# The second product of the last pair of experts in three fp16 terms, with the order of the rounds rearranged

### Which function is being tuned?

```python
xn = layernorm(x)
# attention-like branch
q, k, v = split(rms_norm(xn) @ w_qkv.T); w = exp(rms_norm(k))
y = sigmoid(rms_norm(q)) * cumsum(w * v) / (cumsum(w) + 1e-6)
u, g = split(y @ w_swiglu.T)
attn = xn + (u * silu(g)) @ w_out.T
# experts: each token goes to its 2 best experts, 64 slots for each expert and group
dispatch, combine = routing(xn @ w_router)
expert_in  = einsum('gth,gtec->gech', xn, dispatch)
h          = gelu(einsum('gech,ehf->gecf', expert_in, wi))
expert_out = einsum('gecf,efh->gech', h, wo)
ffn = einsum('gech,gtec->gth', expert_out, combine)
return x + attn + ffn
```

### What was edited?

The second product of experts 6 and 7 is made from fp16 halves in three terms in rounds 1, 2 and 3 (`expert_down16`); in round 0 and for the other experts it stays in float32. The halves of `wo` are made once, in round 0's own list of calls (`round_wo`, `rest_wo`), in the room of the float32 `wi`; the halves of the hidden values are made in every later round, the high one on ScalarE (`hid_high`), the low one on VectorE (`hid_low`). The unused output of the squares (`sq`) becomes fp16. The lists of calls of all engines are rearranged, the banks are given out anew and the waits with them, round 0's overlap with round 1 has a list of its own (`round_1`), and the dummy products that keep TensorE busy in the head go from 16 to 28. The new bank numbers, the waits that follow from them, and the parts of the lists that only change order are cut below, where the text needs none of it.

```diff
+        wi_room = wi_sb[:].rearrange("p e f -> p (e f)").bitcast(F16).rearrange("p (n e k h) -> p n e k h", n=2, e=E, k=KF)
+        wo_hi, wo_lo = wi_room[:, 0], wi_room[:, 1]
...
-        sq = [sb(f"sq{g}", [P, J, 2, H]) for g in range(G)]
+        sq = [sb(f"sq{g}", [P, J, 2, H], F16) for g in range(G)]
...
+        hid_hi = [sb(f"hid_hi{i}", [P, KF, G, C], F16) for i in range(2)]
+        hid_lo = [sb(f"hid_lo{i}", [P, KF, G, C], F16) for i in range(2)]
...
-        WARM_B, WARM_N = (7, 5, 4, 6, 5, 2), (3, 3, 3, 3, 2, 2)
...
+        WARM_B, WARM_N = (5, 1, 5, 6, 4, 2, 3, 3, 4, 3, 4, 5, 6, 4), (2, 2, 2, 2, 2, 2, 2, 2, 2, 2, 2, 2, 2, 2)
...
+        DOWN16 = (6, 7)
+
+        def ring(n, e):
+            return (2 * (n - 1) + DOWN16.index(e)) % 2
...
+            def expert_down16(n, ep):
+                pe.wait_ge(hid_lo_ready[DOWN16.index(2 * ep)], n)
+                pe.wait_ge(hid_lo_ready[DOWN16.index(2 * ep + 1)], n)
+                if n == 1:
+                    pe.wait_ge(wo_lo_ready, 2)
+                pe.wait_ge(hid_ready, nth(n, E, 7))
+                for g in range(G):
+                    for k in range(KF):
+                        for i, (h_half, w_half) in enumerate(HALVES):
+                            for a in range(2):
+                                e = 2 * ep + a
+                                mm = pe.matmul(bank[EO_B[ep]][a * C:(a + 1) * C, g * H:(g + 1) * H],
+                                               (hid_hi, hid_lo)[h_half][ring(n, e)][:, k, g, :],
+                                               (wo_hi, wo_lo)[w_half][:, DOWN16.index(e), k, :],
+                                               start=(g == 0 and k == 0 and i == 0), stop=(k == KF - 1 and i == 2),
+                                               skip_group_check=True)
+                mm.then_inc(eo_done, 1)
...
                 keep_clock(4)
+                keep_clock(5)
+                keep_clock(6)
+                keep_clock(7)
                 turn_w_gate()
                 project(0, 0, 0)
                 project(0, 0, 1)
                 route(0)
                 project(0, 1, 0)
                 project(0, 0, 2)
+                keep_clock(8)
                 project(0, 1, 1)
+                keep_clock(9)
+                project(0, 0, 3)
                 project(0, 1, 2)
-                project(0, 0, 3)
                 positions(0)
-                keep_clock(5)
+                keep_clock(10)
+                keep_clock(11)
+                keep_clock(12)
                 project(0, 1, 3)
+                keep_clock(13)
...
                 expert_up(b, 6)
                 expert_down(b, 2)
                 expert_up(b, 7)
-                attention_out(b, 0)
                 project(a, 0, 0)
                 project(a, 0, 1)
                 project(a, 0, 2)
                 route(a)
+                project(a, 0, 3)
                 project(a, 1, 0)
                 swiglu(b, 1)
                 project(a, 1, 1)
-                project(a, 0, 3)
-                expert_down(b, 3)
+                expert_down16(b, 3)
                 project(a, 1, 2)
+                attention_out(b, 0)
                 positions(a)
...
                 expert_up(3, 6)
+                expert_up(3, 7)
                 expert_down(3, 2)
-                expert_up(3, 7)
                 swiglu(3, 1)
-                expert_down(3, 3)
+                expert_down16(3, 3)
                 attention_out(3, 0)
...
+            def round_wo(e):
+                act.wait_ge(wo_in, 16)
+                act.wait_ge(wi_lo_ready, E)
+                nc.scalar.activation(wo_hi[:, DOWN16.index(e)], wo_sb[:, e], ACT.Copy).then_inc(wo_hi_ready, 1)
+
+            def hid_high(n, e):
+                act.wait_ge(hid_ready, nth(n, E, e))
+                k = 2 * (n - 1) + DOWN16.index(e) - 2
+                if k >= 0:
+                    m, ep = k // 2 + 1, DOWN16[k % 2] // 2
+                    act.wait_ge(eo_done, nth(m, EP, ep))
+                nc.scalar.activation(hid_hi[ring(n, e)][:], hid[e % 4][:], ACT.Copy).then_inc(hid_hi_ready[DOWN16.index(e)], 1)
...
             def gelu(n, e):
                 act.wait_ge(hid_done, nth(n, E, e))
-                if e < 4:
-                    act.wait_ge(eo_done, EP * n)
-                else:
-                    act.wait_ge(eo_done, nth(n, EP, e // 2 - 2))
+                m, last = (n, e - 4) if e >= 4 else (n - 1, e + 4)
+                if m > 0 and last in DOWN16:
+                    act.wait_ge(hid_lo_ready[DOWN16.index(last)], m)
+                elif m >= 0:
...
                 copy_qkv(0, 0, 0)
+                copy_qkv(0, 0, 1)
                 round_wi(5)
-                copy_qkv(0, 0, 1)
                 copy_qkv(0, 1, 0)
                 exp_logits(0)
                 copy_qkv(0, 0, 2)
+                copy_qkv(0, 0, 3)
                 copy_qkv(0, 1, 1)
-                copy_qkv(0, 0, 3)
...
                 gelu(b, 6)
+                hid_high(b, 6)
                 gelu(b, 7)
+                hid_high(b, 7)
                 copy_qkv(a, 0, 0)
                 copy_qkv(a, 0, 1)
                 copy_qkv(a, 0, 2)
+                copy_qkv(a, 0, 3)
+                tanh_gate(b, 1)
                 copy_qkv(a, 1, 0)
...
+            def rest_wo(e):
+                dve.wait_ge(wo_hi_ready, RWO.index(e) + 1)
+                nc.vector.tensor_tensor(wo_lo[:, DOWN16.index(e)], wo_sb[:, e], wo_hi[:, DOWN16.index(e)],
+                                        ALU.subtract).then_inc(wo_lo_ready, 1)
+
+            def hid_low(n, e):
+                dve.wait_ge(hid_hi_ready[DOWN16.index(e)], n)
+                nc.vector.tensor_tensor(hid_lo[ring(n, e)][:], hid[e % 4][:], hid_hi[ring(n, e)][:],
+                                        ALU.subtract).then_inc(hid_lo_ready[DOWN16.index(e)], 1)
...
                 mix(b, 1)
+                hid_low(b, 7)
                 y_high(b, 1)
+                hid_low(b, 6)
                 y_low(b, 1)
...
+                y_low(3, 1)
+                hid_low(3, 6)
+                hid_low(3, 7)
                 eo_high(3, 2)
+                eo_low(3, 2)
                 gate_v(3, 1)
```

More of the change, by code:

```diff
@@ L150, in layer @@
         WT_B = (1, 2, 5, 6, 7, 4)
[L151 to L157, removed]
-        WARM_B, WARM_N = (7, 5, 4, 6, 5, 2), (3, 3, 3, 3, 2, 2)
-        ACC_B = (7, 4)
+        LOGITS_B, POS_B, GATE_B = 4, 3, 5
+        PROJ_B = ((3, 2, 7, 3), (6, 5, 7, 5))
+        TW_B, TKV_B, TQ_B = (7, 2), (4, 3), (1, 7)
+        U_B, V_B = (2, 2), (4, 4)
+        RWO = (6, 7)
+        EIN_B = ((6, 0), (5, 3))
+        HID_B = (6, 0, 2, 5, 5, 6, 5, 0)
+        EO_B = (0, 7, 1, 0)
+        WARM_B, WARM_N = (5, 1, 5, 6, 4, 2, 3, 3, 4, 3, 4, 5, 6, 4), (2, 2, 2, 2, 2, 2, 2, 2, 2, 2, 2, 2, 2, 2)
+        ACC_B = (6, 4)
         x_in = sems("x_in", G)
@@ L321, in keep_clock @@
                     pe.wait_ge(wT_rest_ready, 3)
+                if i == 2:
+                    pe.wait_ge(wT_copied, 3)
+                    pe.wait_ge(wT_rest_ready, 3)
                 if i == 5:
+                    pe.wait_ge(wT_copied, 3)
+                    pe.wait_ge(wT_rest_ready, 3)
+                if i == 8:
+                    pe.wait_ge(logits_ready, 0 + 1)
+                if i == 9:
                     pe.wait_ge(qkv_read[0], nth(0, J, 0))
+                if i == 11:
+                    pe.wait_ge(qkv_read[1], nth(0, J, 1))
+                if i == 12:
+                    pe.wait_ge(qkv_read[1], nth(0, J, 0))
                 for _ in range(WARM_N[i]):
@@ L350, in project @@
                 if (g, j) == (0, 0):
[L351 to L354, removed]
+                    pe.wait_ge(kvsum_ready[1], n)
                 elif (g, j) == (0, 1):
-                    pe.wait_ge(den_ready[1], n)
+                    pe.wait_ge(s_ready[0], n)
+                elif (g, j) == (0, 2):
                     if n == 0:
@@ L359, in project @@
                         pe.wait_ge(wT_rest_ready, 5)
-                elif (g, j) == (0, 2):
-                    pe.wait_ge(gate_copied[0], n)
-                    pe.wait_ge(gate_copied[1], n)
+                    if n > 0:
+                        pe.wait_ge(eo_lo_ready, nth(n - 1, EP, 1))
                 elif (g, j) == (0, 3):
                     if n > 0:
+                        pe.wait_ge(qkv_read[0], nth(n, J, 0))
+                elif (g, j) == (1, 0):
+                    if n == 0:
+                        pe.wait_ge(wT_copied, 6)
+                        pe.wait_ge(wT_rest_ready, 5)
+                    if n > 0:
+                        pe.wait_ge(hid_ready, nth(n - 1, E, 5))
+                elif (g, j) == (1, 1):
+                    if n > 0:
                         pe.wait_ge(hid_ready, nth(n - 1, E, 6))
-                elif (g, j) == (1, 0):
+                elif (g, j) == (1, 2):
+                    pe.wait_ge(qkv_read[0], nth(n, J, 2))
+                elif (g, j) == (1, 3):
                     if n > 0:
```

(201 more changed lines are left out.)

83 lines of the change are left out of this document (34 added, 49 removed).

### What does the profiler show before the change?

The page is one execution under the profiler, slowest core; times in us unless marked ns, Lnnn a source line. Parts: engine busy times, 40 slices in busy tenths (PEclk is TensorE's granted clock), DMA queues, the critical chain, the costliest instruction groups (busy, mean ns, idle before and its releaser), DMA issues.

```text
span 163.2 us, 4964 instructions
## 1 busy us (share of the span) xinstructions
PE 147.1 (90%) x1774; PEld 110.7 (68%) x1774; DVE 131.0 (80%) x332; ACT 121.4 (74%) x363; POOL 80.3 (49%) x126
## 2 busy tenths in 40 slices
PE   3394984899998999999999999999999999999991
PEld 0122431489885687798865897997847968988790
DVE  1788739499999995989998986999989956999531
ACT  3208987999937999899539999897389999893200
POOL 5388059970792269804860869118905695000000
PEclk9999567799999999999999999999999999999999
DMA  4986892912033004970060019910520079000004
GB/s 146 269 324 129 231 286 41 215 56 84 0 63 70 0 8 105 216 197 4 0 129 4 0 47 189 252 39 0 82 50 2 4 170 218 6 4 0 4 0 129
DMA packets 36472, 15.39 MB, mean 94 GB/s; under 512 B 25440, under 2 KB 34400, under 8 KB 36448
## 3 DMA queue, kind: packets, MB, share of 16 engines
q1 hardware_dynamic: 36448, 15.08, 38.6%
HBM read 6.69 MB, written 2.10 MB: 54 GB/s over the span
## 4 chain that ended last, share of the span: by engine, by line
PE 61%; POOL 10%; issue 10%; DVE 8%; DMA 6%; ACT 2%; SPq 1%; POOLq 0%; DVEq 0%; ACTq 0%
PE bank L537 14%; PE bank L512 10%; PE bank L561 7%; PE bank L380 6%; DMA wi_sb<-in_L_ffn_wi_dram 6%; PE bank L467 5%; PE bank L446 5%; POOL rqk L1305 4%; PE bank L552 4%; PE bank L401 2%; PE bank L341 2%; PE bank L413 2%; PE bank L423 2%; DVE wi_lo L883 2%; POOL kv L1311 2%
## 5 line engine op out<-in xcount | busy, mean ns | idle before, releaser
L537 PE MATMUL bank<-wo_sb,hid 128*64 128x128 f32 x512 | 31.5, 276 | 0.0
L537 PEld LDWEIGHTS bank<-wo_sb,hid 128*64 128x64 f32 x512 | 27.6, 137 | 2.6 <-issue 1.4
L764 ACT ACTIVATE hid<-bank 128x512 f32<-128x512 f32 x32 | 18.8, 597 | 10.7 <-PE bank L512 9.9
L512 PE MATMUL bank<-ein_hi,wi_hi 128*128 128x128 f16 x128 | 22.9, 220 | 0.1
L380 PE MATMUL bank<-w_in,xnT 128*128 128x384 f16 x96 | 21.1, 357 | 1.9 <-issue 1.6
L512 PE MATMUL bank<-ein_lo,wi_hi 128*128 128x128 f16 x128 | 22.8, 219 | 0.0
L512 PE MATMUL bank<-ein_hi,wi_lo 128*128 128x128 f16 x128 | 22.8, 219 | 0.0
L704 ACT ACTIVATE sq<-bank 128x128 f32<-128x128 f32 x64 | 18.6, 326 | 4.3 <-PE bank L380 4.3
L722 ACT ACTIVATE eqw<-qkv,rqk 128x128 f32<-128x128 f32 x64 | 19.4, 413 | 1.1 <-POOL rqk L1305 1.1
L467 PE MATMUL bank<-D,xh 128*128 128x512 f16 x64 | 17.2, 408 | 2.1 <-DVE D L983 2.1
L1305 POOL TENSOR_TENSOR rqk<-msq,minus_half 128x8 f32<-128x8 f32 x8 | 15.5, 1939 | 0.6
(11 more groups left out here) (112 smaller groups left out, 352.6 us busy)
## 6 DMA issues: line engine op xcount, KB each, us to landing
xs<-in_L_attn_x_dram SPq DMA_DIRECT2D x8, 256.0 KB, 3.3
wi_sb<-in_L_ffn_wi_dram SPq DMA_DIRECT2D x1, 2048.0 KB, 9.3
out_dram<-out_sb SPq DMA_DIRECT2D x8, 256.0 KB, 2.9
wq_rows<-in_L_attn_w_qkv_dram SPq DMA_DIRECT2D x1, 192.0 KB, 3.9
ws_rows<-in_L_attn_w_swiglu_dram SPq DMA_DIRECT2D x1, 128.0 KB, 8.5
xnT<-xh SPq DMA_TRANSPOSE x8, 3.1
wo_rows<-in_L_attn_w_out_dram SPq DMA_DIRECT2D x1, 64.0 KB, 8.6
DT<-D SPq DMA_TRANSPOSE x4, 7.1
```

What stands on the lines that cost most here:

```text
L512: mm = pe.matmul(bank[HID_B[e]][:, f], (wi_hi, wi_lo)[w_half][:, e, f], (ein_hi, ein_lo)[in_half][:, e].rearrange("p g c -> p (g c)"), sta ...
L537: mm = pe.matmul(bank[EO_B[ep]][a * C:(a + 1) * C, g * H:(g + 1) * H], hid[(2 * ep + a) % 4][:, k, g, :], wo_sb[:, 2 * ep + a, k, :], star ...
L764: nc.scalar.activation(hid[e % 4][:].rearrange("p k g c -> p (k g c)"), bank[HID_B[e]][:], ACT.Gelu_apprx_tanh).then_inc(hid_ready, 1)
```

### How long did it take before?

| what | value |
|---|---|
| time, median of three | 164.59 us |
| the profiled execution's own time, and its span | 164.92 us, 163.2 us |
| busy: TensorE, VectorE, ScalarE, GpSimd | 147.1, 131.0, 121.4, 80.3 us |
| TensorE busy in 40 to 75, 75 to 112, 112 to 148 us | 34.49 of 35.00, 36.35 of 37.00, 35.70 of 36.00 us |
| VectorE busy in the same | 31.30, 33.89, 31.30 us |
| ScalarE busy in the same | 30.18, 31.63, 29.94 us |
| granted TensorE clock in 16 to 20, 20 to 24, 24 to 28, 28 to 32 us | 0.57, 0.58, 0.85, 0.73 |
| granted TensorE clock from 32 us on | 1.00 |
| TensorE busy in 0 to 32 us | 20.9 us |

### Faster or slower?

Run time went up by 2.8%.

The kernel after takes 168.73 us (median of four runs, 167.82 to 168.90) against 164.52 us before on the same chip: the ratio is 1.0275, with a 95% interval of 1.0194 to 1.0356. It is slower, and outside the predicted range of 160.4 to 164.6 us; whether by more than 2% the interval leaves open. The profiled execution took 168.59 us, its span is 166.9 us. Medians here are of all runs of a kernel and ratios leave disturbed runs out, so the two need not agree to the last digit.

A forecast was written before the change was run, and what follows sets the result against it. The prediction took TensorE to bound the kernel from about 32 us to the last store. It summed 164.6 - 1.7 (block) - 0.8 (head) + 0.2 (halves) = 162.3 us, range 160.4 to 164.6 us.

The forecast's parts named there:

- the block: Second product of experts 6 and 7: 1.90 us to 1.34 us, 48 products of 28 ns, saving 1.7 us over three rounds.
- the head: Start of the kernel: earlier mean square and possibly a shorter power on GpSimd, counted as a saving of 0.8 us.
- the halves: Two ScalarE copies and two VectorE subtractions added per round, mostly hidden in VectorE's idle time; charged 0.2 us in all.
- A busy share of 98%: TensorE busy 36.35 of 37.00 us between 75 and 112 us; shortening its products was to count nearly in full.
- the way to the slower side that the prediction named: Two VectorE subtractions delay the second gate product 1.5 us in each of three rounds: 167.5 us; over 2% slower given 0.05.
- the dummy products, counted as nothing: Extra dummy products in the head were to cost nothing, since TensorE idles there and the low clock weighs little.

### Why was the prediction wrong?

- **The step that failed: only the block, the head and the halves were priced, and the rearranged lists not at all.** The argument was that TensorE is busy nearly without a break, so that whatever shortens its products counts; that gave 162.3 us, and 168.73 us were measured. The main cause of the slowdown is the new order of the lists: with that order alone, the block left in float32 and no halves made, the kernel took 167.89 us, 2.4% over the kernel before (interval 1.6 to 3.2%), against 168.73 us and 2.75% for the whole change. TensorE's waits for transposed x are 4.0 us in all in both. The fp16 work alone in the old order, which has none of these waits, also cost 1.9% (0.7 to 3.2%); the two do not add up.
- **What the order does.** A second chain runs beside TensorE in each overlap of two rounds: load of x, statistics, normalisation on VectorE, halves on GpSimd, transposing DMA, projections. Before, it ended as TensorE came to the projections: x landed within 0.2 us of the start of the first of them, and TensorE's products waited for it nowhere. After, they wait 1.75, 1.15 and 1.14 us for the transposed x, 4.0 us in all. The span grew by 3.7 us (163.2 to 166.9); the two are close because another 1.1 us of waiting for the low half of y, at the first gate product, and the 1.3 us that the block gives back nearly cancel. In the second and third overlaps two moves open the gap: VectorE normalises sequence 1 first while GpSimd still halves sequence 0 first (it waits 1.06 us), and the 0.95 us of the attention output, which stood in front of the projections, were moved behind them. In the third a late load of x adds some 0.7 us; in the first only the second of these moves was made, and the first transpose took 4.4 us to land instead of 3.1 us. Put into the kernel before without any fp16 work, in all three overlaps, the two moves gave 170.67 us, 3.0% more (2.2 to 3.9%); alone they gave 1.6% and 1.1%.
- **A busy share of 98% was read as a limit of one engine.** It is as well what two chains look like that arrive together. The table of busy time could not show that; the times at which x lands and the projections begin could.
- **The block: right in kind, mis-sized.** It was to fall from 1.90 to 1.34 us, by side-by-side columns at 28 ns a product. It fell to 1.46 us, 30 ns a product, so 0.44 us were saved in a round and not 0.56 us. The last round, which has no projections, did get 0.44 us shorter. The Trainium skill, in "TensorEngine Tiling (Array Packing)", Restrictions, says that column tiling turns fast weight loading off. The traces agree with that: an fp16 weight load of 64 columns took 110 ns, one of 128 columns 98 ns.
- **The halves: 0.2 us charged, far more paid in the old order.** Their durations were right (0.63 us on ScalarE, 0.69 us on VectorE, each twice a round), but there VectorE's do not hide in its idle time, because they stand in front of the low half of y and of the copy of the logits, for which the second gate product waits. With the block and its halves put alone into the old order the kernel took 167.64 us, 1.9% more (0.7 to 3.2%); that gate product waited 0.71 and 0.70 us in the fastest execution. This is the way to the slower side that the prediction named, at about half the size it gave for a round. In the rearranged order the second gate product does not wait for them in the trace; the two kernels with and without the fp16 work took 168.73 and 167.89 us all the same. In the traces the kernel with it loses its gain in the third overlap, where the late load of x holds up the first gate product by 0.81 us; the float32 kernel has no such wait there. Whether the fp16 work makes that load late was not tested.
- **The head: 0.8 us counted, nothing gained.** The power on GpSimd did end 2 us sooner (3.69 us became 1.65 us), but the first up product started at 35.69 us, and at 35.64 us before: the exponentials that need the power stood in ScalarE's list behind copies that waited for TensorE's last projection. That projection started at 25.65 us, 1.84 us later than before, right behind six dummy products (1.29 us) where there had been two; so the dummy products, counted as nothing, held it up by an estimated 0.9 us (four of the six). One trace says little here: the first up product started at 34.2 to 36.0 us in the five traced kernels with the old head and at 34.5 to 35.8 us in the six with the new one.
- **What stays open.** The two moves are enough for a slowdown of this size, but they are not all that the order costs, and taking them back did not undo it. Taken back together in the rearranged float32 kernel they left 169.22 us, 1.9% over the kernel before: x was then in time, but 2.39 us went to a bank that this test had to use, and twice 0.88 us to a gate result that VectorE's new list makes late. How the rest divides between the lists was not separated, nor was the slow transpose of the first overlap.

### What carries over to other kernels?

Where an engine is busy nearly all the time, look at what arrives just then: for each producer, compare when its data lands with when the busy engine asks for it, and treat a margin of zero as a second limit. A reordering is then priced like any other change, list by list: the same sequence must come first on every engine of a chain, and a product that stands in front of a wait is worth its time as filling. Work added to an engine with idle time is free only behind what others wait for, not in front of it.

### What did the runs show of the hardware that was not expected?

- The eight normalisations of VectorE took 3.31 us while GpSimd was halving x beside them, and 2.17 us when GpSimd was waiting. In the head, a power on GpSimd that began 0.10 us after VectorE's write of D took 3.69 us, and one that began 0.82 us before it 1.65 us. The Trainium skill, in "SBUF — State Buffer", SBUF: two separate sides, says that VectorE and GpSimd share a pair of ports, which VectorE takes for instructions in a two-port mode or with two inputs in SBUF, and that whichever starts first holds it for its whole instruction, while the other waits. The traces agree with that for the normalisations and the first power, but not the other way round: D, begun while the second power ran, took the same 2.29 us.
- With 28 dummy products in place of 16 the granted clock stayed at 1.00 (2.4 GHz) through the head of the kernel after, where it had been 0.57 to 0.85 between 16 and 32 us before. That does not hold for every execution: of the six traced kernels with 28, four fell there, to 0.63 to 0.74 in their lowest stretch of 4 us. Nor did it move the first up product (35.64 and 35.69 us).
- In the first overlap the first of x's two transposes took 4.4 to 4.6 us to land in the six traced kernels with the new order and in the kernel before with both moves, against 3.1 us in the other four. In all seven an instruction packet of 0.02 MB was moved while it was under way. In the kernel before with the fp16 block alone such a packet came at 2.4 us or later after its issue, and it took 3.1 us. That the packet delays it, which would be 1.3 of the 1.75 us waited in the kernel after, was not tried.
